# GNN kernel, sort stage: target keys counted on ScalarE, a row's three words copied in one piece, every fifth lane one-hot made on VectorE

**Trace summary.** How to read it: one execution, slowest core, us unless ns; L and a number is a source line. 1 busy time by engine, 2 the same in 40 slices (tenths; PEclk the granted TensorE clock), 3 DMA queues, 4 the chain that set the end, 5 groups by cost and what they waited for, 6 DMA issues and landing times. The chain is left out here.

```text
span 5477.1 us, 84770 instructions
## 1 busy us (share of the span) xinstructions
PE 3426.9 (63%) x18854; PEld 2416.4 (44%) x18855; DVE 2972.8 (54%) x7589; ACT 2245.6 (41%) x6097; POOL 2650.5 (48%) x2634
## 2 busy tenths in 40 slices
PE   6745665666666777887888875744465545555551
PEld 2312222222222566666666664643454444554541
DVE  7975555555555333333333335965477445555557
ACT  2405555555555344444444447965575000000003
POOL 3774444444444555555555551048831445454551
PEclk8957777777778888888888887876777777777775
DMA  5322222222211555565555567455553111222222
GB/s 166 111 88 65 60 66 60 63 60 60 63 58 47 175 183 185 186 187 186 183 185 186 188 183 206 192 169 189 193 198 77 49 49 51 54 53 53 56 42 31
DMA packets 314701, 637.93 MB, mean 116 GB/s; under 512 B 54383, under 2 KB 188568, under 8 KB 306552
## 3 DMA queue, kind: packets, MB, share of 16 engines
q0 software_dynamic: 99440, 246.85, 16.5%
q1 hardware_dynamic: 172984, 266.76, 15.6%
q10 hardware_dynamic: 42192, 123.38, 6.1%
HBM read 424.53 MB, written 212.24 MB: 116 GB/s over the span
## 5 line engine op out<-in xcount | busy, mean ns | idle before, releaser
L367 POOL DMA_INDIRECT rec_d<-arena x830 | 880.4, 1061 | 844.4 <-issue 541.8
L853 POOL DMA_INDIRECT arena<-b_tab,arena x880 | 838.1, 952 | 752.6 <-DVE arena L874 442.1
L767 PE MATMUL psum<-arena 128*128 128x440 f16 x3360 | 772.1, 390 | 423.0 <-ACT arena L461 204.4
L626 DVE TENSOR_SCALAR arena<-iota_t,arena 128x880 f16<-128x880 f16 x840 | 516.6, 664 | 570.6 <-remote 406.3
L461 ACT ACTIVATE arena<-arena 128x128 f16<-128x128 f16 x1680 | 565.9, 387 | 500.3 <-remote 405.2
L767 PEld LDWEIGHTS psum<-arena 128*128 128x128 f16 x3360 | 346.0, 106 | 845.8 <-DVE arena L626 417.8
L1547 PE MATMUL psum<-arena,x_sb 128*128 128x129 f32 x2304 | 388.3, 343 | 425.1 <-DVE x_sb L1449 364.3
L964 PE MATMUL psum<-weT,arena 128*128 128x256 f32 x1760 | 626.7, 443 | 37.0 <-DVE arena L874 33.4
L1441 DVE TENSOR_TENSOR arena<-psum,arena 128x258 f32 x880 | 375.9, 427 | 487.1 <-remote 301.3
L1547 PEld LDWEIGHTS psum<-arena,x_sb 128*128 128x128 f32 x2304 | 370.9, 255 | 442.7 <-DVE arena L1441 167.7
L874 DVE TENSOR_TENSOR arena<-psum,arena 128x512 f32<-128x512 f32 x440 | 295.7, 688 | 422.7 <-PE psum L967 173.9
(11 more groups left out here) (235 smaller groups left out, 6241.1 us busy)
## 6 DMA issues: line engine op xcount, KB each, us to landing
z_d<-arena ACTq DMA_DIRECT2D x220, 512.0 KB
arena<-z_d SPq DMA_DIRECT2D x44, 2560.0 KB
arena<-rec_d SPq DMA_DIRECT2D x220, 260.0 KB
arena<-in_edge_attr SPq DMA_DIRECT2D x83, 640.0 KB
arena<-early_d SPq DMA_DIRECT2D x34, 516.0 KB, 3.5
arena<-b_tab,arena POOLq DMA_INDIRECT x880
rec_d<-arena POOLq DMA_INDIRECT x831
early_d<-arena POOLq DMA_DIRECT2D x9, 1032.0 KB
```

What stands on the lines that cost most here:

```text
L367: nc.gpsimd.indirect_dma_start(rec_rows, bass.IndirectOffsetOnAxis(e_idx[:, s, k:k + 1], 0), e_buf[:, s, k, :], None).then_inc(s_es[s], 16)
L626: nc.vector.tensor_scalar(hot_tile[:, s, :].rearrange("p (a b) -> p a b", b=TILE_RUN), iota_t[:, :, 0:TILE_RUN], tile_f[:, bass.ds(t, 1)], ...
L767: last = nc.tensor.matmul(bank(4 + 2 * k + h)[:, 0:HALF], hot_lane[:, s, k, :], hot_tile[:, s, h * HALF:(h + 1) * HALF], start=start, stop ...
L853: nc.gpsimd.indirect_dma_start(bg[:, s, k, :], None, b_tab, bass.IndirectOffsetOnAxis(rec[:, s, k, H:H + 1].bitcast(I32), 0)).then_inc(s_b ...
```

**Old kernel.**

- median of 3 runs: 5479.51 us (5434.65 to 5604.78)
- the profiled execution, its own time: 5478.81 us
- its span: 5477.1 us
- mean granted TensorE clock: 0.787
- busy, share of the span: PE, DVE, ACT, POOL: 63%, 54%, 41%, 48%
- 150 to 250 us: busy us of DVE, ACT, PE, POOL: 92.71, 47.96, 80.02, 77.55
- 250 to 400 us: 128.72, 14.21, 72.23, 120.44
- 1000 to 1200 us (list stage): 113.00, 115.86, 127.23, 93.59

**Reference program.**

```python
def _L0_gnn_ref(node_feats, edge_feats, W, b, gamma, beta, edge_index):
    z = jnp.concatenate([node_feats[src], node_feats[dst], edge_feats], axis=1)
    z = z @ W.T + b
    mean = jnp.mean(z, axis=0); var = jnp.mean(jnp.square(z - mean), axis=0)
    z = (z - mean) * jax.lax.rsqrt(var + BN_EPS) * gamma + beta
    msg = jax.nn.sigmoid(z[:, :H]) * jax.nn.softplus(z[:, H:])
    return node_feats + jnp.zeros_like(node_feats).at[src].add(msg)

def _L1_gnn_ref(x, edge_index, W1, b1, W2, b2, gamma, beta):
    msg_sum = jax.ops.segment_sum(x[src], dst, num_segments=N)
    cnt = jax.ops.segment_sum(jnp.ones_like(dst, dtype=x.dtype), dst, num_segments=N)
    local_mean = msg_sum / jnp.maximum(cnt, 1.0)[:, None]
    feature_diff = jnp.tanh(jnp.linalg.norm(x - local_mean, axis=1, keepdims=True))
    h = x + ALPHA * (jax.nn.relu(x @ W1 + b1) @ W2 + b2) * feature_diff
    return layernorm(h) * gamma + beta
# x = layernorm(x + L0(x)); x = layernorm(x + L1(x))
```

**Change tried.** Target keys are no longer counted through 84 one-hots and products. ScalarE takes each of 50 keys over all 840 columns in two passes, a squared distance and then relu(1 - distance) summed into one column; four keys follow each of the fills 3 to 15, and one product over the lanes sums them. Target, source lane and row number stand side by side in `with_row`, and one ScalarE copy a group takes the place of three. In the list stage the second lane one-hot of every fifth column is made by VectorE.

```diff
-        dst_i = tmp([T_PAD], I32)
-        loc1 = tmp([T_PAD], F32)
-        row_i = tmp([T_PAD], I32)
+        with_row = tmp([T_PAD, 3], I32)
...
+        dst_i = v_b.bitcast(I32)
...
-        e_buf = tmp([IN_SLOTS, G_IN, REC], F32)
-        e_idx = tmp([IN_SLOTS, G_IN], I32)
+        e_buf = tmp([IN_SLOTS, G_IN, REC + 1], F32)
...
+        KEYS_PER_FILL, BY_DVE_SLOT = 4, HOTS - 1
...
-                    nc.scalar.activation(e_buf[:, s, :, H:H + 1].bitcast(I32).rearrange("p g a -> p (g a)"), dst_i[:, cols], ACT.Copy).then_inc(s_er[s], 1)
-                    nc.scalar.activation(e_buf[:, s, :, H + 1:H + 2].rearrange("p g a -> p (g a)"), loc1[:, cols], ACT.Copy).then_inc(s_er[s], 1)
-                    nc.scalar.activation(e_idx[:, s, :], row_i[:, cols], ACT.Copy).then_inc(s_er[s], 1)
+                    nc.scalar.activation(e_buf[:, s, :, H:H + 3].bitcast(I32), with_row[:, cols, :], ACT.Copy).then_inc(s_er[s], 1)
+
+                def count_key(k):
+                    act.wait_ge(s_kd, 2 * k)
+                    if k == 0:
+                        nc.scalar.activation(off_key, hi_d, ACT.Square).then_inc(s_kd, 1)
+                    else:
+                        nc.scalar.activation(off_key, hi_d, ACT.Square, bias=iota1[:, k - 1:k], scale=-1.0).then_inc(s_kd, 1)
+                    act.wait_ge(s_kd, 2 * k + 1)
+                    nc.scalar.activation(off_key, off_key, ACT.Relu, bias=ones[:, 0:1], scale=-1.0, accum_out=counts[:, k:k + 1]).then_inc(s_kd, 1)
+
+                def count_keys(g):
+
+                    if g == IN_SLOTS:
+                        act.wait_ge(s_dk, 1)
+                        act.wait_ge(s_const, N_CONST)
+                    for k in range(KEYS_PER_FILL * (g - IN_SLOTS), min(KEYS_PER_FILL * (g - IN_SLOTS + 1), KEYS)):
+                        count_key(k)
...
                     fill(g, g % IN_SLOTS, g // IN_SLOTS if g >= IN_SLOTS else None)
+                    if g >= IN_SLOTS:
+                        count_keys(g)
                     g += 1
...
-                        for i, v in enumerate((v_a, v_b)):
+                        for i, v in enumerate((v_a,) if k % HOTS == BY_DVE_SLOT else (v_a, v_b)):
...
-                with act.Fori(first, FILLED) as it:
-                    for s in range(IN_SLOTS):
-                        fill(IN_SLOTS * it + s, s, it)
+                for g in range(g, IN_SLOTS * FILLED):
+                    fill(g, g % IN_SLOTS, g // IN_SLOTS)
+                    count_keys(g)
...
+                after(nc.vector.tensor_copy(with_row[:, :, 0], dst_i))
...
-                    if b >= 2:
-                        dve.wait_ge(s_cd, b - 1)
-                    hot(hot_c[:, b % 2, :], hi_d, b).then_inc(s_hc, 1)
...
+                    if s == BY_DVE_SLOT:
+                        nc.vector.tensor_scalar(hot_lane[:, s, 1, :], iota1h[:], lane_f[:, bass.ds(t, 1)], v_b[:, bass.ds(t, 1)], ALU.is_equal, ALU.mult)
...
-                    nc.vector.tensor_scalar(lane_f[:, cols], l_i, -1.0, -1.0, ALU.mult, ALU.add)
+                    nc.vector.tensor_scalar(lane_f[:, cols], l_i, 1.0, None, ALU.add)
...
-                    pe.wait_ge(s_hc, b + 1)
-                    nc.tensor.matmul(COUNT_D, onesb, hot_c[:, b % 2, :], start=(b == 0), stop=(b == NB - 1)).then_inc(s_cd, 1)
...
+                pe.wait_ge(s_kd, 2 * KEYS)
+                nc.tensor.matmul(COUNT_D, ones[:], counts, start=True, stop=True).then_inc(s_cd, 1)
```

More of the change, by code:

```diff
@@ L199, in build @@
         hot_s = tmp([4, HB], BF16)
-        hot_c = tmp([2, HK], BF16)
+        off_key = tmp([T_PAD], F16)
+        counts = tmp([KEYS], F32)
         hot_d = tmp([HK], BF16)
@@ L250, in build @@
         s_row = sem("rows_known")
-        s_hc, s_cd = sem("dst_hot_to_count"), sem("dst_counted")
+        s_dk, s_kd, s_cd = sem("dst_keys"), sem("key_distances_and_counts"), sem("dst_counted")
         s_hd, s_rgd, s_card = sem("dst_hot"), sem("dst_ranks"), sem("dst_places")
@@ L266, in build @@
         assert AB_FIRST == (NB - AB_COUNT) // AB_GAP and N_GROUPS_IN == 83
-        COUNT_S, COUNT_D = bank(3)[:, 0:HB], bank(7)[:, 0:HK]
+        COUNT_S, COUNT_D = bank(3)[:, 0:HB], bank(7)[:, 0:KEYS]
         def by_col(v):
@@ L363, in scatter @@
                     pool.wait_ge(s_el[s], it1 * 16)
-                    pool.wait_ge(s_er[s], it1 * 3)
+                    pool.wait_ge(s_er[s], it1)
                     settle(pool, s_turn)
                     for k in range(G_IN):
-                        nc.gpsimd.indirect_dma_start(rec_rows, bass.IndirectOffsetOnAxis(e_idx[:, s, k:k + 1], 0),
-                                                     e_buf[:, s, k, :], None).then_inc(s_es[s], 16)
+                        nc.gpsimd.indirect_dma_start(rec_rows, bass.IndirectOffsetOnAxis(e_buf[:, s, k, REC:REC + 1].bitcast(I32), 0),
+                                                     e_buf[:, s, k, 0:REC], None).then_inc(s_es[s], 16)
                 pool.wait_ge(s_tail0, 16)
@@ L380, in _ @@
                 pool.wait_ge(s_row, NB)
-                nc.gpsimd.indirect_dma_start(rec_rows, bass.IndirectOffsetOnAxis(row_i[0:TAIL, T_IN:T_ALL], 0),
+                nc.gpsimd.indirect_dma_start(rec_rows, bass.IndirectOffsetOnAxis(with_row[0:TAIL, T_IN, 2:3], 0),
                                              t_buf[0:TAIL, :], None).then_inc(s_ts, 16)
@@ L437, in _ @@
                     fill(g, g % IN_SLOTS, g // IN_SLOTS if g >= IN_SLOTS else None)
+                    if g >= IN_SLOTS:
+                        count_keys(g)
                     g += 1
[L439 to L442, removed]
+                assert KEYS_PER_FILL * (IN_SLOTS * FILLED - IN_SLOTS) >= KEYS
+                nc.scalar.activation(t_buf[:, H:H + 1].bitcast(I32), with_row[:, T_IN:T_ALL, 0], ACT.Copy).then_inc(s_tr, 1)
+                nc.scalar.activation(t_buf[:, H + 1:H + 2], with_row.bitcast(F32)[:, T_IN:T_ALL, 1], ACT.Copy).then_inc(s_tr, 1)
                 def distance(t, k):
@@ L446, in distance @@
                         act.wait_ge(s_lane, t + (1 - HOTS))
-                    nc.scalar.activation(off_lane[:, k % HOTS, :], iota1h[:], ACT.Square, bias=lane_f[:, bass.ds(t, 1)]).then_inc(s_off, 1)
+                    nc.scalar.activation(off_lane[:, k % HOTS, :], iota1h[:], ACT.Square, bias=lane_f[:, bass.ds(t, 1)], scale=-1.0).then_inc(s_off, 1)
                 def lanes(b):
@@ L504, in block_tiles @@
                 def block_tiles(counted, n):
-                    after(nc.vector.tensor_reduce(total[:, 0:n], by_col(counted), op=ALU.add, axis=AX_X))
+                    if counted is COUNT_S:
+                        after(nc.vector.tensor_reduce(total[:, 0:n], by_col(counted), op=ALU.add, axis=AX_X))
+                    else:
+                        after(nc.vector.tensor_copy(total, counted))
                     after(nc.vector.tensor_scalar(tnum[:, 0:n], total[:, 0:n], 127.0, None, ALU.add))
@@ L563, in _ @@
                 after(nc.vector.tensor_scalar(t_int, src_i, P - 1, None, ALU.bitwise_and))
-                after(nc.vector.tensor_scalar(loc1, t_int, 1.0, None, ALU.add))
+                after(nc.vector.tensor_scalar(with_row.bitcast(F32)[:, :, 1], t_int, 1.0, None, ALU.add))
                 dve.wait_ge(s_cs, NB)
@@ L582, in _ @@
                 dve.wait_ge(s_dl0, 32)
+                after(nc.vector.tensor_copy(with_row[:, :, 0], dst_i))
                 after(nc.vector.tensor_scalar(t_int, dst_i, 8, None, ALU.logical_shift_right))
                 after(nc.vector.tensor_scalar(v_a, src_i, float(EARLY_BLOCKS * P), float(PAIRS), ALU.is_ge, ALU.mult))
-                after(nc.vector.tensor_tensor(hi_d, t_int, v_a, ALU.add))
+                nc.vector.tensor_tensor(hi_d, t_int, v_a, ALU.add).then_inc(s_dk, 1)
                 for b in range(NB):
@@ L601, in _ @@
                     after(nc.vector.tensor_scalar(k_i, p_i, 7, None, ALU.logical_shift_right))
-                    nc.vector.scalar_tensor_tensor(row_i[:, b * G_IN:(b + 1) * G_IN], l_i, float(SLOTS), k_i, ALU.mult, ALU.add).then_inc(s_row, 1)
+                    nc.vector.scalar_tensor_tensor(with_row[:, b * G_IN:(b + 1) * G_IN, 2], l_i, float(SLOTS), k_i, ALU.mult, ALU.add).then_inc(s_row, 1)
                 tile_blocks()
@@ L606, in _ @@
                 after(nc.vector.tensor_scalar(early_src, tend[:, EARLY_BLOCKS - 1:EARLY_BLOCKS], float(EARLY_TILES), None, ALU.is_le))
-                dve.wait_ge(s_cd, NB)
+                dve.wait_ge(s_cd, 1)
                 block_tiles(COUNT_D, KEYS)
@@ L618, in _ @@
                 after(nc.vector.tensor_scalar(v_b, t_int, 512.0, 1.0, ALU.mult, ALU.add))
-                after(nc.vector.tensor_scalar(t_int, dst_i, 2 * P - 1, None, ALU.bitwise_and))
+                after(nc.vector.tensor_scalar(t_int, with_row[:, :, 0], 2 * P - 1, None, ALU.bitwise_and))
                 after(nc.vector.tensor_tensor(v_b, v_b, t_int, ALU.add))
```

**Predicted.** VectorE was taken to bound the ranking loop up to 386 us, GpSimd's scatters close behind. Sum: 5479 + 13 (later list start) - 22 (list-stage gain) = 5470 us, with 8 chances in 10 for 5405 to 5535.

**After the run.** The kernel now needs 0.74% more time.

The changed kernel takes 5511.07 us (median of 24 runs) against 5473.95 us before; the ratio is 1.0074, with a 95% interval of 1.0048 to 1.010.

The account below looks back on a forecast made before the run.

Parts of the forecast that it names:

- VectorE saves 26 us in the ranking loop: Ranking loop, up to 386 us: hot_c leaves VectorE, 0.31 us a group over 84 groups, 26 us off the bounding engine.
- Each of eight counts delays the loop by about 5 us: Ranking loop, after fills 3 to 10: table copies wait behind about 7 us of ScalarE passes; 40 us against 26 saved.
- The slack of one or two microseconds: Ranking loop at the counts: ScalarE's slack 0.77 us, some 0.2 more from the shorter fill, VectorE perhaps one microsecond ahead.
- How the pass is costed: ScalarE counts: from 0.38 us for 256 elements and 0.597 for 512, a pass over 840 takes about 0.87 us.
- Later counts cost nothing: Ranking loop, counts after the first eight: they fall into ScalarE's waits for scatters and cost nothing.
- The list stage gains 20 to 25 us: List stage: ScalarE drops 0.29 us for every fifth of 840 columns, 49 us at most; 20 to 25 us counted as gained.
- After the sort nothing changes: Everything behind the sort: no change in time.
- The strongest way to slower: Scatters starved, list stage 60 us late, extra VectorE work eats the list's gain and as much again; about 5595 us.

**Why the forecast was wrong.**

The main cause of the slowdown is the counting of target keys on ScalarE, and for about half of it that it stands between the table copies. With VectorE and TensorE counting as before, and the one-piece row copy and VectorE's share of the lane one-hots kept, the kernel takes 0.9888 (0.9835 to 0.9941) of the time of before; with all three parts it takes 1.0074 (1.0048 to 1.010). With the same counts on ScalarE moved behind the tables it takes 0.9981 (0.9946 to 1.0015).

- **VectorE saves 26 us in the ranking loop by no longer making the one-hot for the counts (0.31 us a group).** About half of it. While tables are made, fills stand five groups apart, 17.4 us before (3.48 us a group); between two counts the changed loop runs at 3.31 us a group, bound by the chain of TensorE and ScalarE, so 0.17 us of the 0.31 is won there. Behind the tables the pace goes from 3.31 to 3.10 us a group, 0.21 us. From fill 3 to the last row number the ranks take 242.3 us with the counting of before and 228.3 us with the counts behind the tables: 14 us are saved.
- **Each of eight counts delays the loop by about 5 us, 40 us in all.** This is the step that failed, and by its size: the mechanism is the one named. From fill 3 to the last row number the changed kernel takes 300.0 us, 71.7 us more than with the counts behind the tables, so 9.0 us a count. Four keys hold ScalarE 8.45 us, not 7: a pass over 840 columns takes 0.99 us, not 0.87, and each key ends with a read of the accumulator that moves the next pass by 0.09 us. The slack of one or two microseconds that I counted did not help: the first table after a count took 4.66 us instead of 3.31. A fill with its count and five tables takes 25.5 to 25.7 us instead of 17.4. So the ranks lose 72 us and win 14, where I had 40 against 26; with 5.5 us that were lost before the first count they ended 63.2 us later (361.6 to 424.8 us), and I had put the start of the list 10 to 15 us later where it came 62.5 us later.
- **How the pass is costed.** I drew a line through copies of 256 and 512 elements out of PSUM with no per-lane bias, and used it on 840 elements with one. The trace has 0.98 to 0.99 us for a pass with a bias from memory and 0.89 us for the single pass without one. The Trainium skill, page "ScalarE: Activation LUTs", section "What ACT_TABLE_LOAD costs", gives about 280 ns + 0.833 ns an element with a pointer as bias, by which an estimate for 840 elements is 980 ns. The trace agrees with that.
- **Later counts cost nothing.** Not so. With all counts behind the tables the ranks ended 7 us earlier than with the counting of before (346.5 against 353.4), but the list began at 397.4 against 378.9 us, as VectorE waited 17.7 us for the last count, and the ratio was 0.9981 against 0.9888.
- **The list stage gains 20 to 25 us.** It gained 8 us in the changed kernel (1371.5 to 1363.6), but 41 us with the counting of before (1330.4), with the same list code. ScalarE's work in the stage fell by 50 us in both (779 to 730 us busy), as the forecast had it at most; its idle time rose from 592 to 634 us in the changed kernel and to 601 us with the counting of before. VectorE's fifth of the lane one-hots is a good trade by itself: the one-piece row copy alone measured 1.0009 (0.9972 to 1.0045), both together 0.9888. Much of the idle time goes with the scatters beside the loop. In the kernel before, 106 of the 107 idle times of ScalarE over 1.8 us (487 us in all) begin within a row of scatters, and such rows fill 60% of the stage; with half as many scatters again (each group's first five columns scattered a second time, to a tensor that nothing reads) they sum to 849 us and the list stage takes 1782 us. How scatters are spread differs too: of the groups scattered in the list stage, 54 went alone and 6 in pairs with the counting of before, 38 alone and 22 in pairs in the changed kernel, the rest at the end of the long row that began before the stage; ScalarE's long idle times sum to some 3 to 7 us around one alone and 15 to 18 us around a pair. But the spread does not settle what differs between 1330 and 1364 us: with the counts behind the tables 35 went alone and 26 in pairs, and the list stage took 1343.1 us.
- **After the sort nothing changes.** Right: 3719.1 and 3721.3 us.

The strongest way to slower that I named had the list stage start 60 us late, and that came. Starved scatters did not set it: the list began 24.2 us after the last row number, as before (24.9 us), so the late ranks did. Its second half, that VectorE's extra work eats the gain and as much again, did not come. That 5511 us lies in the range is owed to its width: the start of the list came some 50 us later than I put it, and the list stage gained 14 us less.

What stays open: why the list stage takes 1330, 1343 and 1364 us with the same list code, and by what way a row of scatters holds up the loop. An edge load of a tenth the size changed nothing (1.002, 0.9981 to 1.0058), so it is not the loads' traffic.

**What to carry to other kernels.**

An engine that looks idle (48 us busy of 100) may still hand over in the middle of a tight chain of TensorE and VectorE. Work placed there cost its full length here, once for each place (8.45 us of work, 9.0 us of delay). Put it where the trace shows that engine waiting for something long, and ask also who needs its result: moved behind the tables, the counts cost the ranks nothing and held up the start of the next stage instead. Pieces shorter than the idle time in one turn of the chain were not tried. Cost an instruction from a row of its own kind (bias from memory, accumulator read) and not along a line through others. A change of several parts can hide a good one: here one part was worth 1.2% and another lost 1.9%, each as the difference of two ratios.

**What the runs showed of the hardware.**

- Rows of indirect scatters from GpSimd bring late hand-overs into a loop that shares no data with them: with half as many scatters again, ScalarE's idle times over 1.8 us rose from 487 to 849 us. In one standstill of the kernel before, from 1013.9 to 1022.8 us, VectorE and ScalarE both wait for a count that TensorE's matmuls raise. The last matmul that VectorE's next one-hot needs ends at 1003.7 us by the trace, and TensorE has finished three more columns by 1007.6 us and a fourth by 1015.4 us. The two engines go on within 0.05 us of each other, 1.7 us after GpSimd has ended the last scatter of the row. The trace's own record of that count has an update at 1005.6, one at 1012.7, one at 1022.6 and then four within 0.25 us, where in the running loop they come 0.75 us apart. That the updates are held up, and not TensorE's work (the trace models the ends of matmuls), is argued from this and not shown.
- In the same stretch, from 1010.8 to 1027.8 us, TensorE's granted clock is 1.2 GHz instead of 2.4. Before it fell, TensorE had run only seven matmuls since 1005.2 us. Its matmuls of 440 columns then take 0.57 us instead of 0.35, and follow one another by 0.37 us instead of 0.19.
- The Trainium skill, page "GPSIMD Engine Reference", section "1. Specifications", names a contention of GpSimd with certain VectorE instructions, among them those with two SBUF inputs, over SBUF interfaces that they share. The standstills are something else: they take ScalarE as well as VectorE, and neither has an instruction running. What may be that contention's own effect is small, and shows beside one kind of instruction alone. Of the 173 scatters that the kernel before issued up to its last row number, 71 took over 1.3 us, all of them with VectorE's running sum (L502) in progress as they began; beside its one-hot (L498) one took 0.97 us:

```profile
301.20 0.97 POOL L367 DMA_INDIRECT rec_d<-arena  x1 [0.30 <-issue]
...
301.81 0.41 DVE L498 TENSOR_TENSOR arena<-arena 128x490 bf16<-128x490 f16 x1
302.25 1.18 DVE L502 TENSOR_TENSOR_SCAN arena<-arena 128x490 bf16<-128x490 bf16 x1
302.48 1.73 POOL L367 DMA_INDIRECT rec_d<-arena  x1 [0.31 <-issue]
```

- Two chips differ by 1.5% on the kernel before (5463 and 5384 us), twice the effect studied here.
